# The last stretch of a fused normalise, attend, dense kernel: one tile turned to the transposed path, the last tile split over two banks, GpSimd's fourth sum moved

## The chip, the cores and the metric

The kernel runs on one core of a Trainium2 chip. The metric is the time of one execution on the device in microseconds (us), lower is better. The engines are TensorE (PE in the rows, its weight loads PEld), VectorE (DVE), ScalarE (ACT), GpSimd (POOL) and SyncE (SP), which only issues the DMAs here.

## The reference, cut to what matters

`x` is 16 images of 16 by 16 positions with 128 channels, in float32. `_gn` is a group norm (32 groups of 4 channels) over each image.

```python
def _L0(x, gamma, beta, wq, bq, wk, bk, wv, bv, wo, bo):      # attention over the 16 rows of an image
    mean, var = x.mean((1, 2)), x.var((1, 2))                 # per image and channel
    xn = (x - mean) * rsqrt(var + 1e-5) * gamma + beta
    q, k, v = xn @ wq + bq, xn @ wk + bk, xn @ wv + bv
    attn = softmax(einsum('bid,bjd->bij', rows(q), rows(k)) * 128 ** -0.5)
    out = einsum('bij,bjd->bid', attn, rows(v)) @ wo + bo
    return x + out

x1 = x + _L0(_gn(x), ...)
y  = x1 + tanh(_gn(x1) @ W + b)                               # W is 128 by 128
```

The change lies wholly in the last line: the second group norm, the dense product with `W`, `tanh`, the sum with `x1`, and the stores.

## The kernel before

The 16 images are two halves of 8. A half has 2048 positions by 128 channels and lies in the core either natural (positions on the partitions, as in memory) or transposed (channels on the partitions; tensors that end in `T`). It is cut into 4 tiles of 512 columns, k = 0 to 3, so a tile fills one PSUM bank of 128 by 512 floats. The norms work in the transposed layout, image by image: each image's share of a half has two parts, part 0 in tiles 0 and 1, part 1 in tiles 2 and 3. The normed second input is `x1hat`, the un-normed one `x1T`.

Every engine's program is written out by hand in order, with semaphores between the engines; nothing is scheduled by a tool. A wait on a semaphore therefore holds all that stands behind it on that engine. Six PSUM banks form a ring; the table `LAST_BANK` gives the bank of each late job, and `take_bank` waits until the job that had the bank before has been read. Two more banks, `own`, are used by the norms' small products and, late, by two dense tiles.

A tile of the last line of the reference goes one of two ways.

- Transposed (all four tiles of half 0): `dense_transposed` multiplies with `W` as the weights in one matmul of 512 columns; ScalarE's `tanh` adds the bias `b` per partition and writes `th`; GpSimd's `add_tanh` sums `x1T` and `th` into `th`; `output_natural` turns the sum by four transposes on TensorE; ScalarE (`O_ACT`) or VectorE (`O_DVE`) copies it to `y_nat`.
- Natural (all four tiles of half 1): `x1_natural` transposes `x1T` into a bank; `dense_bias` starts another bank with `b` by a bfloat16 matmul of three rows, and `dense` adds four matmuls whose weights are columns of `x1hat`; ScalarE's `tanh` writes `th`, and VectorE's `result` adds the two into `y_nat`. Only the last tile, (1, 3), is handled in two pieces of 256 columns by ScalarE, VectorE and the stores; its matmuls are not split.

The second norm of half 1 is the last one. Its variance goes to ScalarE for a root (`roots`, between two loads of activation tables), back to VectorE for a reciprocal and `shift` (two small tensors in, one out, line 690), and then three engines norm images by `LAST_SHARES`: in part 0 VectorE takes five images, ScalarE one, GpSimd two; in part 1 four, two and two. `dense` waits for all three (`wait_normalised`). GpSimd does its four sums of half 0 (`add_tanh`) before its share of this norm.

The stores are DMAs on SyncE's queue, one for each tile and one for each half of the last, in the order (0,0), (0,1), (0,2), (1,0), (0,3), (1,1), (1,2), (1,3); each waits for the piece of `y_nat` that it reads. The program ends when all have landed.

Of the kernel before, what the change touches and what calls it, by code (L numbers as in the profile page):

```python
# [22 lines left out]
ALU = mybir.AluOpType  # L23
# [8 lines left out]
TW = 4  # L32
# [11 lines left out]
O_ACT = (2,)  # L44
O_DVE = (0, 1, 3)
# [15 lines left out]
OWN_BANK = {("y", 1, 0): 0, ("y", 1, 1): 1}  # L61
# [3 lines left out]
LAST = [("y", 0, 0), ("y", 0, 1), ("y", 0, 2), ("y", 0, 3), ("o", 0, 0), ("x1", 1, 0), ("x1", 1, 1), ("o", 0, 1), ("x1", 1, 2),  # L65
        ("x1", 1, 3), ("o", 0, 2), ("o", 0, 3), ("y", 1, 2), ("y", 1, 3)]
LAST_BANK = [0, 1, 2, 3, 0, 4, 5, 1, 2, 3, 0, 1, 0, 4]
# [6 lines left out]
def build(nc, x, vectors, weights, bias, out):  # L74
# [4 lines left out]
    with ExitStack() as ctx:  # L79
# [90 lines left out]
        sum_pool, o_dve_read = sem("sum_pool"), sem("o_dve_read")  # L170
# [31 lines left out]
        def bank_read(stage, h, k):  # L202

            if stage == "o":
                return (read["o"], O_ACT.index(k) + 1) if k in O_ACT else (o_dve_read, O_DVE.index(k) + 1)
            if stage == "mix" and h == 1:
                return (mix_copied, 1) if k == K_POOL else (read["mix"], K + k + 1 - (k > K_POOL))
            return read[stage], (k + 1 if stage == "x1" else tile_no(h, k))
# [12 lines left out]
        def _(sp):  # L221
# [6 lines left out]
            for h, k in ((0, 0), (0, 1), (0, 2), (1, 0), (0, 3), (1, 1), (1, 2), (1, 3)):  # L228
                for i, piece in enumerate(pieces(h, k)):
                    sem_read, count = bank_read("o" if h == 0 else "x1", h, k)  # L230
# [6 lines left out]
        def _(pool):  # L237
# [94 lines left out]
            for k in range(K):  # L332
                add_tanh(0, k)
            last_normalise(x1T, x1hat)

        @block.scalar
        def _(act):
# [4 lines left out]
            def evacuate(stage, to, h, tiles=range(K)):  # L342
                for k in tiles:
                    act.wait_ge(made[stage], tile_no(h, k))
                    if stage == "q":
                        ins = act.activation(tile(to[h], k), bank(stage, h, k)[:, :], ACT.Identity, bias=u_kq[:, 0:1])  # L346
                    elif stage == "y":
                        bias_of = vec[:, B1:B1 + 1] if h == 0 else 0.0
# [3 lines left out]
                        ins = act.activation(tile(to[h], k)[:, piece], bank(stage, h, k)[:, piece], ACT.Tanh, bias=bias_of)  # L352
                    else:
                        ins = act.copy(tile(to[h], k), bank(stage, h, k)[:, :])  # L354
# [43 lines left out]

            def exponentials(h):
# [42 lines left out]
            evacuate("o", y_nat, 0, O_ACT)  # L442
            evacuate("y", th, 1)

        @block.tensor
        def _(pe):
# [108 lines left out]
            def output_natural(h, k):  # L555
                pe.wait_ge(sum_pool, k + 1)
# [6 lines left out]
            def dense(h, k):  # L563
# [4 lines left out]
                last.then_inc(made["y"], 1)  # L568

# [51 lines left out]
            x1_natural(1, 0)  # L621
            group_variance(1, 1)
            x1_natural(1, 1)
            output_natural(0, 1)
            x1_natural(1, 2)
            dense_bias(1, 0)
            x1_natural(1, 3)
            pe.wait_ge(var_done[1][1], 1)
            dense_bias(1, 1)
            output_natural(0, 2)  # L630
            dense(1, 0)
            output_natural(0, 3)
            dense(1, 1)
            dense_bias(1, 2)
            dense(1, 2)
            dense_bias(1, 3)
            dense(1, 3)

        @block.vector
        def _(dve):  # L640
# [103 lines left out]

            def output_copy(h, k):
                dve.wait_ge(made["o"], k + 1)
                dve.tensor_copy(tile(y_nat[h], k), bank("o", h, k)[:, :]).then_inc(o_dve_read, 1)

            def result(h, k):
                dve.wait_ge(made["x1"], k + 1)  # L750
# [71 lines left out]
            result(1, 0)  # L822
# [25 lines left out]
```

## Time and profile before

| what | us |
| --- | --- |
| median of 3 runs | 66.13 |
| lowest and highest of them | 65.64, 66.23 |
| the profiled execution | 66.08 |
| its span, from first to last instruction | 64.3 |
| mean granted clock of TensorE | 0.995 of full speed |

The profiled execution's time is 1.8 us longer than its span, for start and end outside the traced instructions. A row of the time line has the start, the length, the engine, the line of the kernel, the operation, what it writes and reads, shapes and count; rows of one kind that follow each other are merged, and then the length is that of the whole run of them. A float32 matmul stands as two instructions. In the chain of waits a row has the start, the length and what the end of the program waited for in that time.

### The profile page before, as it was taken

How to read it: one execution, taken by the hardware profiler on the slowest of the kernel's cores; microseconds unless marked ns; L12 is line 12 of the kernel's file. 1: busy time of each engine (PE TensorE's matmuls, PEld its weight loads, DVE VectorE, ACT ScalarE, POOL GpSimd, SP SyncE). 2: the span in 40 equal slices, each digit the busy share in tenths (PEclk: the TensorE clock that was granted, in tenths of full speed). 3: DMA queues.
4: the chain of work that ended last, by engine and by line, in shares of the span. 5: the costliest groups of instructions: out<-in, count | busy, mean ns of one | idle time of the engine just before them, and what ended most of it. 6: DMA issues, size and time to landing. Idle time of an engine off the chain costs nothing.

```text
span 64.3 us, 1221 instructions
## 1 busy us (share of the span) xinstructions
PE 58.0 (90%) x382; PEld 44.9 (70%) x382; DVE 47.2 (73%) x201; ACT 36.5 (57%) x76; POOL 37.2 (58%) x62
## 2 busy tenths in 40 slices
PE   1999989899999899999999999999999999999500
PEld 0339549497449799899844999999953775977400
DVE  0598669689899679986999543563899679976530
ACT  0703634719996089967048400869927899754400
POOL 5870030209899899301998999796077999600000
PEclk9999999999999999999999999999999999999998
DMA  0689993000000000000000000000000004084872
GB/s 0 189 222 270 314 396 120 0 0 5 0 10 0 0 0 0 0 0 5 0 0 10 5 0 0 0 0 0 0 0 5 0 0 163 0 308 177 327 255 83
DMA packets 2750, 4.61 MB, mean 72 GB/s; under 512 B 436, under 2 KB 695, under 8 KB 2743
## 3 DMA queue, kind: packets, MB, share of 16 engines
q1 hardware_dynamic: 2592, 4.52, 21.0%
q8 instruction: 3, 0.05, 0.3%
q14 instruction: 5, 0.03, 0.2%
q10 hardware_dynamic: 150, 0.01, 0.1%
HBM read 2.43 MB, written 2.10 MB: 70 GB/s over the span
## 4 chain that ended last, share of the span: by engine, by line
PE 67%; DVE 17%; ACT 7%; issue 2%; POOL 1%; DVEq 1%; POOLq 0%
PE ring L540 11%; PE ring L457 9%; PE ring L574 9%; PE ring L527 7%; PE own L516 6%; PE ring L509 5%; PE ring L553 5%; DVE stats L651 5%; PE ring L567 3%; PE own L567 3%; DVE xhat L694 3%; ACT xT L354 2%; ACT xhat L387 2%; DVE mv L657 2%; PE own L496 2%
## 5 line engine op out<-in xcount | busy, mean ns | idle before, releaser
L574 PE MATMUL ring<-idle 128*128 128x512 bf16 x23 | 7.8, 467 | 1.4 <-POOL idle L248 1.4
L293 POOL TENSOR_SCALAR base<-xT,base_affine 128x256 f32<-128x256 f32 x16 | 8.6, 553 | 0.2
L516 PEld LDWEIGHTS own<-xhat,qT 128*128 128x128 f32 x64 | 7.8, 192 | 1.0 <-issue 0.7
L516 PE MATMUL own<-xhat,qT 128*128 128x128 f32 x64 | 8.4, 280 | 0.0
L527 PE MATMUL ring<-AM,xhat 128*128 128x128 f32 x64 | 7.9, 278 | 0.0
L651 DVE BATCH_NORM_STATS2 stats<-xT 128x6 f32<-128x128 f32 x32 | 6.7, 277 | 1.5 <-ACT xT L354 1.5
L540 PE MATMUL ring<-probsT,v_nat 128*128 128x128 f32 x64 | 7.6, 277 | 0.0
L527 PEld LDWEIGHTS ring<-AM,xhat 128*128 128x128 f32 x64 | 7.5, 193 | 0.0
L540 PEld LDWEIGHTS ring<-probsT,v_nat 128*128 128x128 f32 x64 | 7.3, 192 | 0.0
L509 PE MATMUL ring<-xhat,AM 128*128 128x512 f32 x16 | 7.3, 596 | 0.0
L346 ACT ACTIVATE qT<-ring,u_kq 128x512 f32<-128x512 f32 x8 | 5.3, 694 | 3.4 <-PE ring L509 3.4
L282 POOL TENSOR_TENSOR base<-xhat 128x1024 f32<-128x1024 f32 x2 | 4.7, 2360 | 4.3 <-ACT xhat L387 4.3
L651 DVE BATCH_NORM_STATS2 stats<-x1T 128x6 f32<-128x128 f32 x32 | 6.6, 278 | 0.1
L737 DVE TENSOR_TENSOR x1T<-ring,base 128x512 f32<-128x512 f32 x7 | 4.7, 690 | 2.5 <-PE ring L540 2.2
L354 ACT COPY xT<-ring 128x512 f32<-128x512 f32 x8 | 4.4, 596 | 3.7 <-PE ring L457 3.7
L694 DVE TENSOR_SCALAR xhat<-xT,rstd,shift 128x128 f32<-128x128 f32 x18 | 5.8, 389 | 0.1
L319 POOL TENSOR_TENSOR th<-x1T,th 128x512 f32<-128x512 f32 x4 | 5.0, 1276 | 0.6 <-ACT th L352 0.6
L354 ACT COPY v_nat<-ring 128x512 f32<-128x512 f32 x8 | 4.5, 579 | 1.2 <-PE ring L527 1.1
L457 PEld LDWEIGHTS ring<-ident,x_nat 128*128 128x128 f32 x32 | 4.3, 162 | 1.1 <-issue 0.5
L509 PEld LDWEIGHTS ring<-xhat,AM 128*128 128x128 f32 x16 | 2.9, 190 | 3.1 <-issue 3.1
L574 PEld LDWEIGHTS ring<-idle 128*128 128x128 bf16 x23 | 2.6, 120 | 3.5 <-issue 1.7
L457 PE MATMUL ring<-ident,x_nat 128*128 128x128 f32 x32 | 4.9, 297 | 0.0
(119 smaller groups left out, 106.9 us busy)
## 6 DMA issues: line engine op xcount, KB each, us to landing
x_nat<-x_dram SPq DMA_DIRECT2D x8, 256.0 KB, 5.8
out_dram<-y_nat SPq DMA_DIRECT2D x7, 256.0 KB, 3.0
w_sb<-weights_dram SPq DMA_DIRECT2D x1, 320.0 KB, 5.9
out_dram<-y_nat SPq DMA_DIRECT2D x2, 128.0 KB, 2.2
b<-bias_dram ACTq DMA_DIRECT2D x1, 1.5 KB
vec<-vectors_dram ACTq DMA_DIRECT2D x1, 3.5 KB, 4.0
```

The source lines that it names most:

```text
L293: last = pool.tensor_scalar(of_image(base[h], b), of_image(xT[h], b), base_affine[h][:, 0, b:b + 1], base_affine[h][:, 1, b:b + 1], ALU.mu ...
L319: pool.tensor_tensor(tile(th[h], k), tile(x1T[h], k), tile(th[h], k), ALU.add).then_inc(sum_pool, 1)
L346: ins = act.activation(tile(to[h], k), bank(stage, h, k)[:, :], ACT.Identity, bias=u_kq[:, 0:1])
L354: ins = act.copy(tile(to[h], k), bank(stage, h, k)[:, :])
L457: last = pe.transpose(col(out_t, i), col(src[h], TW * k + i), ident[:, :])
L509: pe.matmul(o[:, :], AM[:, 0:C], tile(xhat[h], k), start=True, stop=True).then_inc(made["q"], 1)
L516: pe.matmul(o, col(qT[h], w), col(xhat[h], w), start=(w == 0), stop=(w == W - 1))
L527: last = pe.matmul(col(o, i), col(xhat[h], TW * k + i), AM[:, C:2 * C], start=True, stop=True)
L540: last = pe.matmul(col(o, i), col(v_nat[h], TW * k + i), probsT[h][:, :], start=True, stop=True)
L574: pe.matmul(o[:, :], idle[:, 0:P], idle[:, :], start=True, stop=True)
L651: last = dve.bn_stats(stats[n][h][:, b, part, :], of_part(src[h], b, part))
L694: last = dve.tensor_scalar(of_part(to[h], b, part), of_part(src[h], b, part), factor(n, h)[:, b:b + 1], shift[n][h][:, b:b + 1], ALU.mult, ...
```

## The change

Tile (1, 0), the first of half 1, goes the transposed way (`BACK` lists those tiles, `NATURAL` the other three). Its sum of `x1T` and `th` is done by VectorE, in the place where VectorE's `result(1, 0)` stood; its copy to `y_nat` by ScalarE, between the `tanh` of tile (1, 2) and that of tile (1, 3). Its store goes behind that of (1, 1), and that of (0, 3) ahead of both.

Tile (1, 3) is multiplied in two pieces of two matmuls, each with a bias matmul of its own of 256 columns, in two banks (`dense_in_two`); ScalarE's first `tanh` waits for the first piece and its second for the second.

On GpSimd the fourth sum, of tile (0, 3), stands behind its share of the last norm.

```diff
+BACK = [(0, 0), (0, 1), (0, 2), (0, 3), (1, 0)]
+NATURAL = [(1, 1), (1, 2), (1, 3)]
+SUM_POOL = [(0, 0), (0, 1), (0, 2), (0, 3)]
-O_ACT = (2,)
-O_DVE = (0, 1, 3)
+O_ACT = [(0, 2), (1, 0)]
+O_DVE = [(0, 0), (0, 1), (0, 3)]
...
-OWN_BANK = {("y", 1, 0): 0, ("y", 1, 1): 1}
+OWN_BANK = {("y", 1, 1): 0, ("y", 1, 2): 1}
...
-LAST_BANK = [0, 1, 2, 3, 0, 4, 5, 1, 2, 3, 0, 1, 0, 4]
+LAST_BANK = [0, 1, 2, 3, 0, 4, 5, 1, 2, 0, 3, 1, 0, 3, 4]
...
-            for h, k in ((0, 0), (0, 1), (0, 2), (1, 0), (0, 3), (1, 1), (1, 2), (1, 3)):
+            for h, k in ((0, 0), (0, 1), (0, 2), (0, 3), (1, 1), (1, 0), (1, 2), (1, 3)):
...
-            for k in range(K):
-                add_tanh(0, k)
+            for h, k in SUM_POOL[:3]:
+                add_tanh(h, k)
             last_normalise(x1T, x1hat)
+            add_tanh(*SUM_POOL[3])
...
                         for piece in pieces(h, k)[:-1]:
                             act.activation(tile(to[h], k)[:, piece], bank(stage, h, k)[:, piece], ACT.Tanh, bias=bias_of).then_inc(read[stage], 1)
+                            act.wait_ge(made[stage], tile_no(h, k) + 1)
...
             last_normalise(x1T, x1hat)
-            evacuate("o", y_nat, 0, O_ACT)
-            evacuate("y", th, 1)
+            output_copy(0, 2)
+            evacuate("y", th, 1, range(0, 3))
+            output_copy(1, 0)
+            evacuate("y", th, 1, range(3, K))
...
+            def dense_in_two(h, k):
+
+                wait_normalised(1, h, k)
+                for n, stage in enumerate(("y", "y_rest")):
+                    o = take_bank(stage, h, k)
+                    piece, columns = pieces(h, k)[n], range(n * TW // 2, (n + 1) * TW // 2)
+                    pe.matmul(o[:, piece], ones3[:, :], b_rows[:, columns.start:columns.stop, :], start=True, stop=False)
+                    for i in columns:
+                        last = pe.matmul(col(o, i), col(x1hat[h], TW * k + i), w_sb[:, W1], start=False, stop=(i == columns[-1]))
+                    last.then_inc(made["y"], 1)
...
+            def add_tanh(h, k):
+                dve.wait_ge(read["y"], tile_no(h, k))
+                dve.tensor_tensor(tile(th[h], k), tile(x1T[h], k), tile(th[h], k), ALU.add).then_inc(sum_dve, 1)
...
             last_normalise(x1T, x1hat, 1)
-            result(1, 0)
+            add_tanh(1, 0)
             output_copy(0, 3)
             result(1, 1)
```

On TensorE the order before, from the third set of transposes behind the small product of the variance to the end (`th` is a sum to be turned, `x1T` an un-normed tile to be turned, `b_rows` a bias; counts are of matmuls as written):

```order
L457 MATMUL ring<-ident,x1T 128x128 x4
L561 MATMUL own<-b_rows,ones 128x512
L457 MATMUL ring<-ident,x1T 128x128 x4
L561 MATMUL own<-b_rows,ones 128x512
L457 MATMUL ring<-ident,th 128x128 x4
L567 MATMUL own<-w_sb,x1hat 128x128 x4
L457 MATMUL ring<-ident,th 128x128 x4
L567 MATMUL own<-w_sb,x1hat 128x128 x4
L561 MATMUL ring<-b_rows,ones 128x512
L567 MATMUL ring<-w_sb,x1hat 128x128 x4
L561 MATMUL ring<-b_rows,ones 128x512
L567 MATMUL ring<-w_sb,x1hat 128x128 x4
```

The same stretch of TensorE's program after the change:

```order
L473 MATMUL ring<-ident,x1T 128x128 x4
L580 MATMUL own<-b_rows,ones 128x512 x2
L473 MATMUL ring<-ident,th 128x128 x4
L569 MATMUL ring<-x1hat,w_sb 128x512
L586 MATMUL own<-w_sb,x1hat 128x128 x4
L473 MATMUL ring<-ident,th 128x128 x4
L586 MATMUL own<-w_sb,x1hat 128x128 x4
L473 MATMUL ring<-ident,th 128x128 x4
L595 MATMUL ring<-b_rows,ones 128x256
L597 MATMUL ring<-w_sb,x1hat 128x128 x2
L595 MATMUL ring<-b_rows,ones 128x256
L597 MATMUL ring<-w_sb,x1hat 128x128 x2
```

One set of transposes of `x1T` and one dense tile with its bias are gone, a matmul of 512 columns and a third set of transposes of `th` have come, and the bias of (1, 2) now stands ahead of the first dense tile. The three sets of `th` here are (0, 2), (0, 3) and (1, 0).

On GpSimd the end of the program before, from the small root of half 0's second norm on:

```order
L299 TENSOR_TENSOR rstd<-var,minus_half 128x8
L305 TENSOR_SCALAR x1hat<-x1T,rstd,shift 128x8x16 x6
L331 TENSOR_TENSOR x1T<-x1T,base 128x512
L319 TENSOR_TENSOR th<-x1T,th 128x512 x4
L313 TENSOR_SCALAR x1hat<-x1T,rstd,shift 128x8x16 x4
```

And after:

```order
L306 TENSOR_TENSOR rstd<-var,minus_half 128x8
L312 TENSOR_SCALAR x1hat<-x1T,rstd,shift 128x8x16 x6
L338 TENSOR_TENSOR x1T<-x1T,base 128x512
L326 TENSOR_TENSOR th<-x1T,th 128x512 x3
L320 TENSOR_SCALAR x1hat<-x1T,rstd,shift 128x8x16 x4
L326 TENSOR_TENSOR th<-x1T,th 128x512
```

The fourth sum has gone from ahead of the four normed images to behind them.

## Rows read from the trace of the kernel before

**Rows 1.** Busy time, share of the span and instructions of each engine, whole span.

```profile
PE 58.0 (90%) x382; PEld 44.9 (70%) x382; DVE 47.2 (73%) x201; ACT 36.5 (57%) x76; POOL 37.2 (58%) x62
```

**Rows 2.** The chain that ended last, its last 9.5 us: start, length, what.

```profile
51.60 0.17 DVE spread L667
51.82 0.39 PE own L496 x2
52.20 1.36 PE ring L457 x12
...
54.79 0.59 PE ring L457 x4
55.38 0.91 PE own L567 x8
56.29 0.44 PE ring L457 x4
...
59.03 0.32 PE ring L561
59.34 1.10 PE ring L567 x8
...
60.47 0.39 ACT th L350
```

**Rows 3.** Time line of VectorE in the last norm, and its last two sums.

```profile
52.95 0.67 DVE L690 SCALAR_TENSOR_TENSOR shift<-group_mv,rstd 128x8 f32<-128x8 f32 x1
53.66 1.42 DVE L707 TENSOR_SCALAR x1hat<-x1T,rstd,shift 128x128 f32<-128x128 f32 x5
55.00 0.68 DVE L747 COPY y_nat<-ring 128x512 f32<-128x512 f32 x1
55.60 1.10 DVE L707 TENSOR_SCALAR x1hat<-x1T,rstd,shift 128x128 f32<-128x128 f32 x4
...
60.95 0.76 DVE L753 TENSOR_TENSOR y_nat<-ring,th 128x256 f32<-128x256 f32 x2 [0.50 <-ACT th L350]
```

**Rows 4.** Time line of GpSimd, its four sums and its share of the last norm.

```profile
48.64 4.95 POOL L319 TENSOR_TENSOR th<-x1T,th 128x512 f32<-128x512 f32 x4 [0.59 <-ACT th L352]
53.72 1.94 POOL L313 TENSOR_SCALAR x1hat<-x1T,rstd,shift 128x128 f32<-128x128 f32 x4
```

**Rows 5.** Time lines of VectorE and GpSimd at four earlier places.

```profile
20.63 0.72 POOL L285 TENSOR_TENSOR base<-base 128x256 f32<-128x256 f32 x1
20.68 0.69 DVE L717 SCALAR_TENSOR_TENSOR base_affine<-base_affine,cv,ones 128x8 f32<-128x8 f32 x1
...
23.61 1.08 POOL L293 TENSOR_SCALAR base<-xT,base_affine 128x256 f32<-128x256 f32 x2
23.67 1.10 DVE L694 TENSOR_SCALAR xhat<-xT,rstd,shift 128x128 f32<-128x128 f32 x2
...
27.01 0.60 DVE L694 TENSOR_SCALAR xhat<-xT,rstd,shift 128x128 f32<-128x128 f32 x2
...
41.44 0.16 DVE L690 SCALAR_TENSOR_TENSOR shift<-group_mv,rstd 128x8 f32<-128x8 f32 x1
```

**Rows 6.** Time line of ScalarE: one earlier tanh, the last table load, the last norm.

```profile
50.45 0.69 ACT L352 ACTIVATE th<-ring,vec 128x512 f32<-128x512 f32 x1 [0.17 <-PE ring L553]
...
52.70 1.28 ACT L440 ACT_TABLE_LOAD   x1
53.99 1.26 ACT L395 ACTIVATE x1hat<-x1T,shift,rstd 128x128 f32<-128x128 f32 x3
55.41 0.59 ACT L354 COPY y_nat<-ring 128x512 f32<-128x512 f32 x1 [0.16 <-PE ring L457]
```

**Rows 7.** Time line of TensorE: the four transposed dense tiles of half 0.

```profile
46.81 3.60 PE L553 MATMUL ring<-x1hat,w_sb 128*128 128x512 f32 x8
```

**Rows 8.** The last store's issue; DMA rate of 60 to 61 us (last number, GB/s).

```profile
61.78 0.44 SPq L232 DMA_DIRECT2D out_dram<-y_nat  x1
...
60.00:61.00 1.00, 0.43 (x4) 0.24 (x3) 0.50 (x2) 0.53 (x2) 0.00 (x0) 1.00 1.04 379
```

More of the change, by code:

```diff
@@ L169, in build @@
         mask_done = sem("mask_done")
-        sum_pool, o_dve_read = sem("sum_pool"), sem("o_dve_read")
+        sum_dve, sum_pool, o_dve_read = sem("sum_dve"), sem("sum_pool"), sem("o_dve_read")
         mix_copied, pool_added = sem("mix_copied"), sem("pool_added")
@@ L204, in bank_read @@
             if stage == "o":
-                return (read["o"], O_ACT.index(k) + 1) if k in O_ACT else (o_dve_read, O_DVE.index(k) + 1)
+                return (read["o"], O_ACT.index((h, k)) + 1) if (h, k) in O_ACT else (o_dve_read, O_DVE.index((h, k)) + 1)
+            if stage == "x1":
+                return read["x1"], NATURAL.index((h, k)) + 1
             if stage == "mix" and h == 1:
                 return (mix_copied, 1) if k == K_POOL else (read["mix"], K + k + 1 - (k > K_POOL))
-            return read[stage], (k + 1 if stage == "x1" else tile_no(h, k))
+            return read[stage], tile_no(h, k)
         def pieces(h, k):
@@ L347, in evacuate @@
                     elif stage == "y":
-                        bias_of = vec[:, B1:B1 + 1] if h == 0 else 0.0
+                        bias_of = vec[:, B1:B1 + 1] if (h, k) in BACK else 0.0
                         for piece in pieces(h, k)[:-1]:
                             act.activation(tile(to[h], k)[:, piece], bank(stage, h, k)[:, piece], ACT.Tanh, bias=bias_of).then_inc(read[stage], 1)
+                            act.wait_ge(made[stage], tile_no(h, k) + 1)
                         piece = pieces(h, k)[-1]
-                        ins = act.activation(tile(to[h], k)[:, piece], bank(stage, h, k)[:, piece], ACT.Tanh, bias=bias_of)
+                        source = bank("y_rest", h, k) if len(pieces(h, k)) > 1 else bank(stage, h, k)
+                        ins = act.activation(tile(to[h], k)[:, piece], source[:, piece], ACT.Tanh, bias=bias_of)
                     else:
@@ L397, in last_normalise, with output_copy @@
                     last.then_inc(norm_act[1][1], 1)
+            def output_copy(h, k):
+                act.wait_ge(made["o"], BACK.index((h, k)) + 1)
+                act.copy(tile(y_nat[h], k), bank("o", h, k)[:, :]).then_inc(read["o"], 1)
             def exponentials(h):
@@ L555, in output_natural @@
             def output_natural(h, k):
-                pe.wait_ge(sum_pool, k + 1)
+                if (h, k) in SUM_POOL:
+                    pe.wait_ge(sum_pool, SUM_POOL.index((h, k)) + 1)
+                else:
+                    pe.wait_ge(sum_dve, 1)
                 transposes("o", th, h, k)
@@ L620, in _ @@
             group_means(1, 1)
-            x1_natural(1, 0)
+            x1_natural(1, 1)
             group_variance(1, 1)
-            x1_natural(1, 1)
+            x1_natural(1, 2)
             output_natural(0, 1)
-            x1_natural(1, 2)
-            dense_bias(1, 0)
             x1_natural(1, 3)
+            dense_bias(1, 1)
             pe.wait_ge(var_done[1][1], 1)
-            dense_bias(1, 1)
+            dense_bias(1, 2)
             output_natural(0, 2)
-            dense(1, 0)
+            dense_transposed(1, 0)
+            dense(1, 1)
             output_natural(0, 3)
-            dense(1, 1)
-            dense_bias(1, 2)
             dense(1, 2)
-            dense_bias(1, 3)
-            dense(1, 3)
+            output_natural(1, 0)
+            dense_in_two(1, 3)
         @block.vector
```

10 lines of the change are left out of this document (5 added, 5 removed).

## The prediction

> **What bounds the kernel now.** The busy shares come first: TensorE is busy for 90% of the span, the next engine for 73% [rows 1]. That is a mean over the kernel, so the stretch that is changed is read in the chain of waits, from the end backwards [rows 2]. It runs over TensorE without a gap from 51.82 to 60.45 us, then over ScalarE's first half of the last `tanh`, then over VectorE's two half sums, which end at 60.95 + 0.76 = 61.71 [rows 3]; the last store is issued at 61.78 [rows 8]. From 61.71 to the end of the span at 64.3 is 2.6 us of store and end. So each 0.1 us by which VectorE's last half sum comes earlier is 0.1 us of the time, as long as the stores keep up.
>
> TensorE's chain hides a second one that is nearly as late. VectorE's `shift` takes 0.67 us from 52.95, its first five normed images end at 53.66 + 1.42 = 55.08, and the first dense tile of half 1, which needs them, ends its eight passes from 55.38 on in the chain [rows 2, 3]. Work taken off TensorE ahead of that tile alone buys little; the norm must come earlier too.
>
> **The norm comes 0.51 us earlier.** The same `shift` on tensors of the same size took 0.16 us at 41.44, and 0.67 at 52.95 [rows 3, 5]. What differs is GpSimd: its four sums run from 48.64 to 53.59, and the slow `shift` ends at 53.62, 0.03 behind them [rows 3, 4]. An earlier pair shows the same: a small operation of VectorE from 20.68 ends at 21.37, GpSimd's sum from 20.63 at 21.35 [rows 5]. VectorE's operation with two inputs from SBUF waits for GpSimd's to end. With the fourth sum behind the norm, GpSimd is idle from about 52.37 (three sums of 4.95 / 4 = 1.24 us), so I take `shift` at 0.16: 53.11 instead of 53.62. VectorE's five images then end at 54.57, GpSimd's four at 53.72 - 0.51 + 1.94 = 55.15. ScalarE gains nothing: its table load ends at 53.98, its images at 55.25 [rows 6], which is before the second part is asked for and before 54.57 for the single image of part 0.
>
> **TensorE's own account.** Taken out: four transposes of `x1T` (0.44, as the chain's set at 56.29), a bias (0.32) and four dense products of two passes each (0.91), 1.67 us [rows 2]. Added: a matmul of 512 columns, of which four took 3.60 us with 0.16 of that beside the next work, so 0.86 each [rows 7], and four transposes, 0.44; 1.30 us. The balance is -0.37. The place of the first dense tile: three sets of transposes end at 52.20 + 1.36 = 53.56, two biases follow at 0.32 each and a set at 0.59 [rows 2], 54.80. The norm at 54.57 is just in time, so tile (1, 0) ends at 55.66 and tile (1, 1) at 56.57; the old chain had its second dense tile end at 56.73 + 0.89 = 57.62. So far 1.05 us is won.
>
> **What is late next.** Two things give much of it back. The transposes of (0, 3) now wait for GpSimd's fourth sum: 55.15 + 1.28 = 56.43, against TensorE ready at about 56.41. That costs 0.07 at most, and the set ends at 57.08. The fourth sum's other effect is on VectorE. Its second share of the norm, four images in 1.10 us [rows 3], starts 0.51 earlier, at 55.09, and would end at 56.19. But now GpSimd's sum runs from 55.15 to 56.43 right across it. VectorE's norming of images (`tensor_scalar`, from SBUF to SBUF) takes 0.60 us for two with GpSimd idle; beside GpSimd's operations at 23.61, of 0.54 us each, two took 1.10, one for each operation of GpSimd's [rows 5]. So these wait as well. No row shows such an image beside a sum of 1.28 us; the bounds are nothing (the images go on at 0.26, end 56.19), and all four behind the sum (the first ends at 56.51, three more at 0.26: 57.28). I take the second, since the small operations in rows 3 and 5 waited to the end of a sum of this kind. In the old order there was no such meeting: the four images came after GpSimd had finished at 55.66 [rows 4].
>
> The Trainium skill's page "SBUF — State Buffer", section "Who interferes with whom", has VectorE and GpSimd share one pair of ports, locked for a whole instruction by whoever issues first, and counts `tensor_scalar` among those that can take it. By that the first image, issued at 55.09, would go ahead, the sum would run from 55.42 to 56.70 and the other three images to about 57.3: the same end by another order. The pair at 23.61 agrees with it; no run here has yet shown the order of these two.
>
> From 57.28 the sum is: 0.05 for the semaphore (51.77 to 51.82 in the chain); tile (1, 2), whose eight passes from a standing start I put at 1.08, a little under the 1.10 behind a bias [rows 2]; 58.41. Transposes of (1, 0), 0.44; 58.85. What they turn is ready: ScalarE's `tanh` of (1, 0), 0.69 behind its copy of (0, 2), 0.59 [rows 6], ends near 56.5, and VectorE's sum, behind the four images from about 57.2, takes some 0.6 to 0.76 (a copy of as many columns 0.68, two half sums 0.76 [rows 3]); done by 58.0, hidden by 0.2 us at the least. VectorE's copy of (0, 3) and `result(1, 1)` queue behind it, 0.6 each in steady pace, to about 59.0. The second piece's bank waits for `result(1, 1)`, and asks at 59.6: hidden by 0.6.
>
> **The last tile in two.** Before, bias and eight passes took 0.32 + 1.10 = 1.42 [rows 2]. Now two biases of half the width, each between 0.16 (half) and 0.32 (no saving); I take 0.21, since weights and start do not shrink. Each piece is 0.21 + 0.65 = 0.86, so the first is ready at 59.71 and the second at 60.57: the split itself costs 0.30 of TensorE's time. What it gives comes behind: before, from TensorE's end at 60.45, two half tanhs and two half sums took 1.26; now the second tanh starts at once: 0.02 + 0.39 + 0.09 + 0.42 = 0.92. Net gain 0.04, between -0.18 and +0.14 for the bias's bounds. ScalarE's copy of (1, 0) runs 58.96 to 59.54, between two tanhs, done before 59.71. VectorE ends at 60.57 + 0.92 = 61.49.
>
> **The sum.** 61.71 - 61.49 = 0.22 us earlier. The stores: the last six leave from 58.4 on, 1.31 MB, 3.5 us at the 379 GB/s of [rows 8]: 61.9, and less than 1 us more for the start, against a last issue at 61.56 and an end 2.5 us behind it, as now. They keep up, without much to spare; at 300 GB/s they would take 4.4 us and eat the gain. SyncE's new order follows that in which the tiles are made, so no store holds an earlier one. From 66.08, the profiled execution, 0.05 under the median of the runs, **65.85 us**.
>
> **The rivals.**
>
> 1. *The images are not held by the sum.* Then tile (1, 2) starts at 57.08, and everything behind it follows TensorE: 57.99, 58.43, 59.29, 60.15, VectorE at 61.07, gain 0.64: 65.45. For it: beside GpSimd's own images at 53.72 VectorE's five took 1.42, 0.28 each, hardly more than alone. Against it: the pair at 23.61, and `shift` itself [rows 3, 5].
> 2. *Slower: VectorE keeps GpSimd out.* If VectorE's four images in a row hold off the sum instead, it starts at 56.19 and ends at 57.47, the transposes of (0, 3) start at 57.52, and from there to VectorE's end is 4.59 (61.07 - 56.48 in the first rival): 62.11, 0.40 later than now, 66.5. The change loses from the point where the fourth sum ends after 57.07. For it: GpSimd's images beside VectorE's took 0.49 each, and 0.54 for twice the width without. Against: every wait in rows 3 and 5 is VectorE's.
> 3. *`shift` isn't freed.* If its 0.67 us has another cause, all in the main case from the norm on is 0.51 later: VectorE at 62.00, 66.35. Against it stands the row at 41.44.
>
> **How the numbers follow.** Main case 0.52, first rival 0.25, second 0.10, third 0.06; 0.07 for what isn't listed. The range takes in the first rival with some spread of runs below it and the most of the second and third: 65.25 to 66.45. A measurement of this kernel tells about 1% from no change, 0.66 us. The main case (0.28 under the median) is within it; of the first rival (0.68 under) half is beyond; of the second and third, at 0.3 to 0.4 over the median, little is. That gives faster 0.18, same 0.75, slower 0.07.
>
> **What would show it.** In the changed profile: `shift` at 0.16; VectorE's five images ending near 54.6; GpSimd's fourth sum near 55.15 to 56.45; four images of 1.1 us stretched to about 2.1 and ending near 57.3 (or 1.1, for the first rival); a gap of some 0.25 on TensorE ahead of tile (1, 2), put down to VectorE; two pieces of 0.8 to 0.95 at the end; one half tanh and one half sum behind TensorE's end. I am wrong if the stretch of the images is missing, if the fourth sum ends after 57, or if the last store waits on the queue and not on VectorE.

## The result: no gain, and a loss of half a per cent to one

| | before | after |
| --- | --- | --- |
| median, us | 66.21 (20 runs) | 66.44 (20 runs) |
| lowest to highest, us | 65.64 to 66.74 | 66.14 to 68.16 |
| profiled execution, us (its span) | 66.08 (64.3) | 66.20 (64.4) |
| ratio of the times, 95% interval | | 1.0058 [1.0032, 1.0084] |
| the same, a second set of 6 runs | | 1.0106 [1.0052, 1.0160] |

The ratios leave out runs that lie over 1.5% above the fastest of their kernel, and a value that is read from the profile of such a run stands in round brackets below. The forecast was 65.85, a gain of 0.4% on the median of 66.13 that was known then; the kernel became slower by 0.6%. That is within the 1% that a measurement of this kernel is taken to tell, but it came twice.

Below, times are mostly counted from the start of VectorE's last `spread` operation, the first row of [rows 2], since the program ahead of it is the same in both kernels and starts it at another time in each execution. It starts at 51.60 in the profile of before and at 51.31 in that of after. The chain of waits of the changed kernel answers to [rows 2]:

```profile
51.31 0.16 DVE spread L695
...
52.66 0.18 DVE shift L718
...
52.87 1.43 DVE x1hat L735 x5
54.30 0.60 DVE y_nat L779
54.89 2.08 DVE x1hat L735 x4
...
57.02 1.16 PE own L586 x8
58.18 0.44 PE ring L473 x4
58.62 0.21 PE ring L595
58.83 0.64 PE ring L597 x4
59.47 0.21 PE ring L595
59.68 0.66 PE ring L597 x4
...
60.36 0.39 ACT th L362
...
60.77 0.42 DVE y_nat L785
```

The chain has moved from TensorE to VectorE in its middle: `shift`, five images, a copy, four images, and only then the dense tile (1, 2) at 57.02. It ends with VectorE's last half sum at 60.77 + 0.42 = 61.19, which is 9.88 behind `spread`; before it was 61.71 - 51.60 = 10.11 [rows 2, 3]. So VectorE is done 0.23 us earlier, as forecast. The time lines of VectorE and GpSimd in the last norm answer to [rows 3, 4]:

```profile
52.66 0.17 DVE L718 SCALAR_TENSOR_TENSOR shift<-group_mv,rstd 128x8 f32<-128x8 f32 x1
52.87 1.43 DVE L735 TENSOR_SCALAR x1hat<-x1T,rstd,shift 128x128 f32<-128x128 f32 x5
...
54.82 2.15 DVE L735 TENSOR_SCALAR x1hat<-x1T,rstd,shift 128x128 f32<-128x128 f32 x4
...
52.94 1.94 POOL L320 TENSOR_SCALAR x1hat<-x1T,rstd,shift 128x128 f32<-128x128 f32 x4 [0.87 <-DVE shift L718]
54.85 1.27 POOL L326 TENSOR_TENSOR th<-x1T,th 128x512 f32<-128x512 f32 x1
```

`shift` is short, and the second group of images is 2.15 us long instead of 1.10, stretched over GpSimd's sum. What came behind VectorE is another matter. The last six stores of the changed kernel, (0,3), (1,1), (1,0), (1,2) and the two halves of (1,3), are issued at 58.20, 58.79, 59.32, 59.69, 60.44 and 61.23. The view of the DMA issues has for each of them, in this order, the size and the time in us from issue to landing:

```profile
out_dram<-y_nat SPq DMA_DIRECT2D x1, 256.0 KB, 2.7
out_dram<-y_nat SPq DMA_DIRECT2D x1, 256.0 KB, 2.9
out_dram<-y_nat SPq DMA_DIRECT2D x1, 256.0 KB, 3.0
out_dram<-y_nat SPq DMA_DIRECT2D x1, 256.0 KB, 3.2
out_dram<-y_nat SPq DMA_DIRECT2D x1, 128.0 KB, 3.1
out_dram<-y_nat SPq DMA_DIRECT2D x1, 128.0 KB, 2.8
```

So they land at 60.9, 61.7, 62.3, 62.9, 63.5 and 64.0, one every 0.5 to 0.8 us, whatever the spacing of their issues. Before, the last two halves, issued at 61.41 and 61.78, took this:

```profile
out_dram<-y_nat SPq DMA_DIRECT2D x1, 128.0 KB, 2.2
out_dram<-y_nat SPq DMA_DIRECT2D x1, 128.0 KB, 2.2
```

The last landing is thus at 61.78 + 2.2 - 51.60 = 12.4 behind `spread` before, and at 61.23 + 2.8 - 51.31 = 12.7 after: 0.3 us later although VectorE is 0.2 earlier. That is the size of the loss, 0.58% of 66.2 = 0.38 us. The table of windows shows the transfers of the changed kernel (last number of a row the rate in GB/s, the one ahead of it the busy share of the DMA engines); it answers to the DMA row of [rows 8]:

```profile
58.00:59.00 1.00, 1.00 (x9) 0.71 (x8) 0.85 (x3) 0.78 (x2) 0.00 (x0) 1.00 0.06 23
59.00:60.00 1.00, 1.00 (x8) 0.76 (x8) 0.62 (x2) 0.67 (x2) 0.00 (x0) 1.00 1.00 363
60.00:61.00 1.00, 0.32 (x3) 0.13 (x2) 0.64 (x2) 0.38 (x1) 0.00 (x0) 1.00 1.07 313
61.00:62.00 1.00, 0.00 (x0) 0.00 (x0) 0.20 (x1) 0.00 (x0) 0.00 (x0) 1.00 1.04 341
62.00:63.00 1.00, 0.00 (x0) 0.00 (x0) 0.00 (x0) 0.00 (x0) 0.00 (x0) 1.00 0.88 284
63.00:64.00 1.00, 0.00 (x0) 0.00 (x0) 0.00 (x0) 0.00 (x0) 0.00 (x0) 0.69 0.08 14
```

Idle to 59, then full for four microseconds. In the profile of before, tile (1,0) was stored at 57.74, and the late stores had gaps to catch up in; its rows beside the one in [rows 8]:

```profile
58.00:59.00 1.00, 1.00 (x9) 0.88 (x9) 0.96 (x2) 0.26 (x1) 0.00 (x0) 1.00 0.46 168
59.00:60.00 1.00, 1.00 (x8) 0.77 (x8) 0.29 (x2) 0.60 (x1) 0.00 (x0) 1.00 0.61 221
...
61.00:62.00 1.00, 0.00 (x0) 0.00 (x0) 0.71 (x2) 0.13 (x1) 0.00 (x0) 1.00 0.80 285
62.00:63.00 1.00, 0.00 (x0) 0.00 (x0) 0.00 (x0) 0.00 (x0) 0.00 (x0) 1.00 0.72 237
```

### The profile page after: what moved, and what is told of

It is laid out like the page before. It is cut to its first block, busy times and chain, and to the rows that moved or that the text cites. A ratio compares the mean times of both kernels' runs of the same rounds, so it can differ in the third digit from the quotient of the medians.

```text
span 64.4 us, 1211 instructions
## 1 busy us (share of the span) xinstructions
PE 57.7 (90%) x376; PEld 44.1 (69%) x376; DVE 47.7 (74%) x201; ACT 37.0 (58%) x77; POOL 37.2 (58%) x62
## 4 chain that ended last, share of the span: by engine, by line
PE 58%; DVE 25%; ACT 7%; issue 3%; POOL 1%; DVEq 0%; POOLq 0%
PE ring L556 11%; PE ring L604 9%; PE ring L543 7%; PE own L532 6%; DVE x1hat L735 5%; PE ring L569 5%; PE ring L525 5%; DVE stats L679 5%; PE ring L473 5%; DVE xhat L722 3%; ACT xT L364 2%; ACT xhat L397 2%; DVE mv L685 2%; PE ring L597 2%; DVE y_nat L779 2%
## 5 line engine op out<-in xcount | busy, mean ns | idle before, releaser
L569 PE MATMUL ring<-x1hat,w_sb 128*128 128x512 f32 x10 | 4.7, 600 | 0.0
```

The source lines that it names most:

```text
L569: pe.matmul(o[:, :], w_sb[:, W1], tile(x1hat[h], k), start=True, stop=True).then_inc(made["y"], 1)
```

## The experiments

The account to be tested, theory A in the expectations: the engines gain what was forecast, and the queue of late stores eats it, because tile (1,0) now leaves at 59.32 (8.0 behind `spread`) instead of 57.74 (6.1). Rival B has the last store slow for a reason of its own, or, in most expectations, VectorE's end alone deciding; rival C has the loss on the engines, in one part of the change; rival D has the kernel before held by its stores as well. Times are ratios to the kernel before, run beside it. VectorE's end and the last landing are from each kernel's one profile, counted from `spread`.

| kernel | ratio [95%] | VectorE's end | last landing |
| --- | --- | --- | --- |
| before | 1 | 10.11 | 12.36 |
| after | 1.0058 [1.0032, 1.0084] | 9.88 | 12.67 |
| after, ScalarE copies (0,3) | 1.0026 [0.9982, 1.0070] | 9.89 | 12.40 |
| after, store of (1,0) left out | 0.9990 [0.9953, 1.0027] | 9.88 | 11.88 |
| before, stores bunched | 1.0201 [1.0154, 1.0248] | 10.11 | 13.65 |
| after, fourth sum first | 1.0073 [1.0028, 1.0118] | (9.91) | (13.4) |
| before, only the sum moved | 0.9981 [0.9947, 1.0016] | 10.50 | 12.80 |
| the same again | 1.0051 [1.0014, 1.0088] | 10.49 | 12.87 |
| before, only the split | 1.0012 [0.9979, 1.0046] | 10.02 | 12.33 |
| before, only the tile | 1.0046 [1.0009, 1.0083] | 10.02 | 12.45 |
| after, fourth sum last | 0.9963 [0.9924, 1.0002] | (9.48) | (13.01) |
| the same again | 0.9974 [0.9927, 1.0021] | (9.48) | (12.96) |
| fourth sum first, (0,3) early | 1.0019 [0.9973, 1.0064] | 9.92 | 12.65 |
| before, store of (1,0) left out | 0.9980 [0.9944, 1.0016] | 10.11 | 12.31 |
| after, three stores left out | 0.9894 [0.9857, 0.9930] | (9.87) | (11.77) |
| before, the same three left out | 1.0017 [0.9985, 1.0050] | 10.11 | 12.33 |
| (0,3) early and (1,0) early | 1.0107 [1.0061, 1.0152] | 9.91 | 12.74 |
| after again | 1.0106 [1.0052, 1.0160] | (9.88) | (13.6) |
| after, last tile in one store | 1.0017 [0.9978, 1.0056] | 9.87 | 12.36 |
| that, and ScalarE copies (0,3) | 0.9990 [0.9951, 1.0029] | 9.88 | 12.35 |

**Less or later in the queue.** First three kernels in which VectorE ends when it did (9.89, 9.88, 10.11) and the store queue is changed. In the first, ScalarE copies (0,3) in VectorE's place.

```diff
-O_ACT = [(0, 2), (1, 0)]
-O_DVE = [(0, 0), (0, 1), (0, 3)]
+O_ACT = [(0, 2), (0, 3), (1, 0)]
+O_DVE = [(0, 0), (0, 1)]
```

> The changed kernel, with the copy of tile (0, 3) done by ScalarE between the tanh of (1, 1) and that of (1, 2), where it is idle from 57.07 to 58.22, and not by VectorE. Theory A (the stores are the bound: the last 1.31 MB leave in one bunch from 58.20 on and keep the DMA engines full to 62.6): the stores of (0, 3) and (1, 1) go out some 0.55 us earlier, at 57.65 and 58.2, VectorE's last half sum stays where it is, and the time falls by 0.4 to 0.55 us, to a ratio of 0.997 to 1.000 against the kernel before. Rival B (the store behind the last half sum is slow for a reason of its own, such as a single DMA engine held up): no change, 1.006.

Measured 1.0026 [0.9982, 1.0070]. The store of (0,3) leaves 0.6 us earlier and the last one lands at 12.40 instead of 12.67. The direction fits, but the ratio lies above the 0.997 to 1.000 that theory A gave, and the interval holds both no loss and the loss.

```diff
-for h, k in ((0, 0), (0, 1), (0, 2), (0, 3), (1, 1), (1, 0), (1, 2), (1, 3)):
+for h, k in ((0, 0), (0, 1), (0, 2), (0, 3), (1, 1), (1, 2), (1, 3)):
```

> The changed kernel with the store of tile (1, 0) left out, 256 KB of the last 1.31 MB; all else as it was. Theory A: the bunch ends about 0.5 us earlier, so that the last store ends some 2.2 us behind its issue again and not 2.8; the time falls by 0.4 to 0.6 us, a ratio of 0.997 to 1.000 against the kernel before. Rival B: no change, 1.006.

Measured 0.9990 [0.9953, 1.0027]: the loss is gone once the late store of (1,0) is. That another store of the row, left out, would have done less was not tried.

```diff
-for h, k in ((0, 0), (0, 1), (0, 2), (1, 0), (0, 3), (1, 1), (1, 2), (1, 3)):
+for h, k in ((0, 0), (0, 1), (0, 2), (1, 1), (1, 0), (0, 3), (1, 2), (1, 3)):
```

> The kernel before, with the stores of (1, 0) and (0, 3) put behind that of (1, 1) on the queue, so that the last 1.31 MB leave in one bunch from 59.07 on; nothing else is changed, and VectorE's last half sum still ends at 61.71. Theory A: 1.31 MB at 364 GB/s from 59.93 on end at 63.5 and land near 64.5, 0.5 us later than now: a ratio of 1.006 to 1.010. Rival B: no change, within 1.002.

Measured 1.0201 [1.0154, 1.0248]. This is the kernel before with nothing changed but the order of three stores; VectorE ends at 10.11 as it did, and the time is 2% longer, at least twice what theory A had expected. Its last four stores took, from issue to landing:

```profile
out_dram<-y_nat SPq DMA_DIRECT2D x1, 256.0 KB, 3.8
out_dram<-y_nat SPq DMA_DIRECT2D x1, 256.0 KB, 3.8
out_dram<-y_nat SPq DMA_DIRECT2D x1, 128.0 KB, 3.3
out_dram<-y_nat SPq DMA_DIRECT2D x1, 128.0 KB, 3.5
```

A half store that takes 2.2 us in the kernel before takes 3.5 behind a queue, and the last landing is 1.3 us later. That late stores alone can cost more than this change is about is thereby shown.

**One part alone.** The fourth sum ahead of the norm again, in the changed kernel; then each part of the change alone in the kernel before.

```diff
-            for h, k in SUM_POOL[:3]:
+            for h, k in SUM_POOL:
                 add_tanh(h, k)
             last_normalise(x1T, x1hat)
-            add_tanh(*SUM_POOL[3])
```

> The changed kernel with GpSimd's fourth sum back ahead of its share of the last norm; the other two parts of the change stay. Both theories: shift takes 0.67 us again, VectorE's four images of part 1 take 1.1 and not 2.08, and end about 0.5 us earlier than in the changed kernel in spite of the late start; tile (1, 2) no longer waits for them. Theory A: the store of (0, 3) goes out some 0.2 us earlier and the time falls by 0.2 us, a ratio of 1.002 to 1.004. Rival B: only VectorE's end counts, which comes 0.05 us earlier: 1.005.

Measured 1.0073 [1.0028, 1.0118], no better and no worse than the changed kernel, where theory A had a small gain (1.002 to 1.004); `shift` is back at 0.66 us and VectorE's four images at 1.10, and VectorE ends at the same 9.9. What the freed `shift` gave, the held images take.

```diff
-            for k in range(K):
+            for k in range(K - 1):
                 add_tanh(0, k)
             last_normalise(x1T, x1hat)
+            add_tanh(0, K - 1)
```

> The kernel before with one part of the change alone: GpSimd's fourth sum behind its share of the last norm. Theory A: shift takes 0.16 us and the norm starts 0.5 us earlier, but TensorE was not waiting for it and gains nothing; the transposes of (0, 3) now wait for the sum (56.48 in place of 56.13), which puts all behind them 0.35 us later, and VectorE's four images stretch to 2.1 us beside the sum. VectorE's last half sum ends 0.35 us later, at the old spacing of the stores: a ratio of 1.004 to 1.007. Rival C (the move of the sum is the gain in the change and another part the loss): 0.995 or less.

Measured 0.9981 [0.9947, 1.0016], a miss: the profile shows VectorE 0.39 us later (10.50), and the times showed nothing. It was run again:

> The kernel before with only the fourth sum moved, a second time. Its first profile had the last store land 0.44 us later than in the kernel before (12.80 against 12.36), which is 0.7%, and its times did not show it (0.998). Theory A, that the last landing sets the time: 1.004 to 1.008, and the first result was chance. Rival: 0.996 to 1.000 again; then differences of 0.4 us between profiles of two kernels don't carry over to their times one to one, and no step of the explanation may rest on a profile alone.

The second time 1.0051 [1.0014, 1.0088], with a profile equal to the first within 0.1 us. TensorE stands still there for the sum, as the end of GpSimd's row and the releaser in brackets show:

```profile
55.52 1.26 POOL L319 TENSOR_TENSOR th<-x1T,th 128x512 f32<-128x512 f32 x1
...
56.83 0.44 PE L458 MATMUL ring<-ident,th 128*128 128x128 f32 x2 [0.18 <-POOL th L319]
```

The two results overlap only at 1.0014 to 1.0016. By the second the profile carries over to the time; the first stays unexplained, and single ratios here are not to be read closer than some 0.4%.

```diff
-            dense_bias(1, 3)
-            dense(1, 3)
+            dense_in_two(1, 3)
```

> The kernel before with one part of the change alone: the last tile multiplied in two pieces in two banks. Theory A: TensorE ends 0.3 us later, VectorE's last half sum 0.05 us earlier, the store of the first half leaves 0.6 us earlier, the DMA engines are not full here: 0.998 to 1.001. Rival C (the second bias and bank are the loss): 1.004 or more.

Measured 1.0012 [0.9979, 1.0046]: alone the split can't be told from no change, with VectorE's end at 10.02 and the last landing at 12.33; the interval just reaches rival C's 1.004.

```diff
+BACK = [(0, 0), (0, 1), (0, 2), (0, 3), (1, 0)]
+NATURAL = [(1, 1), (1, 2), (1, 3)]
...
-for h, k in ((0, 0), (0, 1), (0, 2), (1, 0), (0, 3), (1, 1), (1, 2), (1, 3)):
+for h, k in ((0, 0), (0, 1), (0, 2), (0, 3), (1, 1), (1, 0), (1, 2), (1, 3)):
```

> One part of the change alone: tile (1, 0) the transposed way, its stores' order included; GpSimd's fourth sum ahead of the norm and the last tile whole, as before. Theory A: TensorE is done some 0.25 us earlier, and VectorE's last half sum too, but the stores of the last 1.31 MB leave in one bunch from about 58.1 on, in the order of the changed kernel, and the end does not come earlier: 1.002 to 1.007. Rival B (only VectorE's end counts): 0.996 to 0.998.

Measured 1.0046 [1.0009, 1.0083], as theory A had it, with VectorE 0.09 us earlier than before (some 0.25 was expected) and the last landing 0.09 later. Of the three parts this one has its interval wholly above 1, but so has the second set of the sum alone, and a landing 0.09 us later is 0.14% and not 0.46%. That the transposed tile is the part that loses is not shown.

**The other side of the images.** GpSimd's fourth sum waits for VectorE's sum of (1,0), so that it meets no image; the transposes of (0,3) stand between the two pieces of (1,3), ScalarE copies it, and its store leaves ahead of the last half.

```diff
+            pool.wait_ge(sum_dve, 1)
             add_tanh(*SUM_POOL[3])
...
-            output_natural(0, 3)
             dense(1, 2)
...
                 for n, stage in enumerate(("y", "y_rest")):
+                    if n == 1:
+                        output_natural(0, 3)
```

> The changed kernel with GpSimd's fourth sum held back until VectorE has done its images and its sum of (1, 0); the transposes of (0, 3) stand between the two pieces of the last tile, ScalarE copies (0, 3), and its store leaves ahead of the last half. Theory A: VectorE's four images take 1.1 us, TensorE has no wait ahead of (1, 2), VectorE's last half sum ends 0.35 us earlier than in the changed kernel, and the stores start at (1, 1) near 57.7 and are spread out up to the end: 0.988 to 0.996 against the kernel before. Rival B: 0.990. If the fourth sum is late for the transposes between the two pieces (it should end near 58.4, asked for at 58.7), 1.000.

Measured 0.9963 [0.9924, 1.0002], where theory A had 0.988 to 0.996. VectorE's four images take 1.10 us again with `shift` still at 0.17, and TensorE goes from (1,1) to (1,2) without a gap, 16 passes in one row of the chain of waits:

```profile
55.34 1.10 PE ring L571 x2
56.43 1.78 PE own L588 x16
58.22 0.44 PE ring L475 x4
```

These rows are of the second run of this kernel:

> The version that holds the fourth sum until VectorE has done its sum of (1,0), a second time. VectorE's last half sum ends at 9.5, 0.4 us ahead of the changed kernel's. Theory A: without a store issue that is held up, the six late stores land one behind another from about 8.9 on, the last near 12.4, as in the kernel before: 0.996 to 1.002, so the gain of VectorE is lost in the stores. Rival B: 0.990 to 0.994.

Measured 0.9974 [0.9927, 1.0021]. VectorE ends at 9.48, 0.63 us or 1% earlier than in the kernel before; at most 0.8% reaches the time, and no change is inside both intervals. In both profiles one store's issue took 1.2 us (the last section has more on such issues), so the landings near 13.0 may be later than those of other runs.

**Earlier stores.** The fourth sum ahead of the norm, and tile (0,3) turned and copied before (1,1) is multiplied:

```diff
-            dense(1, 1)
             output_natural(0, 3)
+            dense(1, 1)
             dense(1, 2)
...
-            add_tanh(1, 0)
             output_copy(0, 3)
+            add_tanh(1, 0)
```

> The changed kernel with GpSimd's fourth sum ahead of the norm again, the transposes of (0, 3) directly behind the first dense tile and VectorE's copy of it directly behind its four images. Theory A: VectorE's last half sum ends as in the changed kernel (the two differ by 0.03 us from the variance on), but the store of (0, 3) leaves 1.2 us earlier, and only 1.05 MB are left for the bunch, from 0.3 us later on: the store behind VectorE's end takes 2.0 to 2.3 us and not 2.8, and the time is 0.994 to 0.998 of the kernel before. Rival B: 1.006, as the changed kernel.

Measured 1.0019, a miss: the store of (0,3) leaves 1.0 us earlier and the last landing stays at 12.65. The five stores behind it still leave from 7.5 to 9.9 and still land one behind another, so emptying the queue ahead of them was of no use to the last landing; the interval holds no loss and half a per cent. The next version turns (1,0) ahead of (1,2) too, stores it ahead of (1,1), and has ScalarE copy both tiles:

```diff
             dense(1, 1)
-            dense(1, 2)
+            half_bias(1, 3, 0)
             output_natural(1, 0)
+            dense(1, 2)
             dense_in_two(1, 3)
```

> The version with GpSimd's four sums ahead of the norm and tile (0,3) turned right behind the first dense tile, with one thing more: tile (1,0) is turned ahead of the dense tile (1,2) and not behind it, ScalarE copies (0,3) and (1,0), and the store of (1,0) goes ahead of that of (1,1). From the squared deviations of VectorE, the point from which the tails of all kernels here are counted, its store should leave at about 7.3 us instead of 8.0, that of (1,2) at about 8.9 instead of 8.4, and VectorE's last half sum should end at 9.9 as it did. Theory A (the stores land one behind another, a whole tile 0.65 to 0.8 us and a half 0.35 to 0.65 behind the one before it once they queue, and the time goes by the last landing): the last store lands near 12.3 instead of 12.65; 0.3 to 0.5% under the version it is made from, so 0.996 to 1.000 of the kernel before. Rival B (VectorE's end decides): as the version it is made from, 1.002.

Measured 1.0107, a miss again. The store of (1,0) leaves at 7.5 and not 8.0, but (1,2) is made later and leaves at 9.2 instead of 8.4, so it and the two halves now queue; the halves took 2.8 and 2.7 us. Work that is done earlier at one place made the last three stores later.

**The store queue out of the way.** The controls leave stores out: in the kernel before the one of (1,0), and in both kernels those of (0,3), (1,1) and (1,0).

> The kernel before with the store of tile (1, 0) left out. Theory A in its simple form (the stores bound the changed kernel alone): the engines of the DMA have room here, and the time stays within 0.997 to 1.001. Rival D (the kernel before is held by its stores as well in many executions): 0.996 or less.

> The changed kernel with the stores of (0, 3), (1, 1) and (1, 0) left out; all computing stays. With the DMA engines free the last store ends some 2.0 us behind VectorE's last half sum: theory A has 0.990 to 0.994 against the kernel before, and 0.23 us (0.0035) under the run of the kernel before with the same stores left out. Rival B: above 1.000.

> The kernel before with the stores of (0, 3), (1, 1) and (1, 0) left out; all computing stays. Theory A in its simple form: 0.997 to 1.000, since its stores were hardly in the way. Rival D: 0.994 or less.

Measured 0.9980 and 1.0017 in the kernel before, whose tail is not set by these stores, and 0.9894 [0.9857, 0.9930] in the changed one. With room in the queue the change is a gain of about 1%. Between the last two it is 1.2%, where 0.35% was expected. The three stores that are left at the end of the changed kernel took, from issue to landing:

```profile
out_dram<-y_nat SPq DMA_DIRECT2D x1, 256.0 KB, 2.6
out_dram<-y_nat SPq DMA_DIRECT2D x1, 128.0 KB, 2.1
out_dram<-y_nat SPq DMA_DIRECT2D x1, 128.0 KB, 1.9
```

The last half takes 1.9 us here, against 2.2 before, where two halves leave 0.37 us apart, and 2.8 after. So the split's spacing of the halves was worth 0.3 us more than VectorE's end shows, and the queue took all of it: the last landing is at 11.77 here and at 12.33 in the kernel before with the same stores left out.

**The last tile in one store.** The queue's last two items are half stores, which land 0.65 and 0.48 us behind the one ahead in the changed kernel. Here both are one store, issued only when the second half is summed:

```diff
-for i, piece in enumerate(pieces(h, k)):
-    sp.wait_ge(sem_read, count + i)
-    sp.dma_start(tile(out_n[h], k)[:, piece], tile(y_nat[h], k)[:, piece])
+sp.wait_ge(sem_read, count + len(pieces(h, k)) - 1)
+sp.dma_start(tile(out_n[h], k), tile(y_nat[h], k))
```

> The changed kernel with the last tile stored by one DMA when both its halves are summed, not by two; its engines do what they did, so VectorE's last half sum ends at 9.9 from the squared deviations, later than which the last store cannot leave. Theory A (the stores land one behind another, and the two half stores, of shorter packets, land 0.65 and 0.48 us behind the one before them): the store of (1,2) lands at 11.5 as in the changed kernel, and a whole tile issued at 9.9 lands 2.4 us after its issue, at 12.3 instead of 12.7. Ratio to the kernel before 0.997 to 1.003. Rival B (VectorE's end decides, and the stores are no queue): a store that starts only when the whole tile is there lands later, not earlier; a half store that meets nothing lands 1.9 us after its issue, a whole one 2.4, so 0.5 us is lost: 1.012 to 1.018.

Measured 1.0017 [0.9978, 1.0056], as the account by the queue had it and under the rival's 1.012 to 1.018. Engines as in the changed kernel, the last half sum at 61.04 + 0.42 - 51.59 = 9.87; the issue at 61.49 in the time line, and its landing:

```profile
61.49 0.33 SPq L238 DMA_DIRECT2D out_dram<-y_nat  x1
...
out_dram<-y_nat SPq DMA_DIRECT2D x1, 256.0 KB, 2.5
```

It lands at 64.0 - 51.59 = 12.4. A store of twice the size that starts 0.8 us later than the first half did lands 0.3 us earlier than the second half did. The halves move in packets of 1 KB and whole tiles in packets of 2 KB; whether that is why was not tried.

> The same, and ScalarE copies tile (0,3), so that its store leaves 0.6 us earlier and the queue has more slack. Theory A: the last landing is bound by the last store's own 2.4 us, at 12.3, as in the run beside it; a store issue that is held up has more room here: 0.995 to 1.002. Rival B: as the run beside it, 1.012 to 1.018.

Measured 0.9990 [0.9951, 1.0029], as expected: the last landing is the same 12.35.

**The changed kernel again.**

> The changed kernel a second time, on the same chip as the other three. Theory A: 1.003 to 1.008 as at first, with the last store 2.7 us or more behind VectorE's last half sum. If it is under 1.001, the loss at first was one of chip or chance.

Measured 1.0106 [1.0052, 1.0160]: more than the 1.003 to 1.008 expected, and clearly a loss.

No version that stores everything beats the kernel before beyond its interval. Both versions with one last store land where it lands, 12.36, and can't be told from it; the version with the fourth sum last has the lowest two ratios of those that store everything.

## Why the prediction was wrong

Its engine side held to 0.1 us at each step, counted from `spread` (forecast, then measured). That the end fits to 0.01 is in part luck, since small misses cancel.

- **`shift` is freed**: 0.16, 0.17. VectorE's five images end at 2.97, 2.99. It is GpSimd's sum that held it: in every kernel with the sum ahead `shift` takes 0.66 to 0.68 us, in every one with the sum behind 0.17.
- **The fourth sum**: ends at 4.83, 4.81. Tile (0,3)'s transposes end at 5.48, 5.56.
- **The images are held**: end at 5.68, 5.66. With the sum out of the way (fourth sum last) the four take 1.10, so the first rival's condition does not hold here, though its price was about right: VectorE's end 9.48 there, where it said 61.07 - 51.60 = 9.47. The image that waited had started first: its row begins at 54.82 and is 1.38 us long, the sum's begins at 54.85. The Trainium skill's page "SBUF — State Buffer", section "Who interferes with whom", has whoever issues first take the shared ports. By that rule the sum would have begun 0.33 us later; the measurement decides, and the order of the starts did not tell here who waits. GpSimd's own fourth image still ran until 52.94 + 1.94 = 54.88, which may be why; that was not tried. The same section of the Trainium skill has the one that waits blocked for the other's whole instruction. The four images agree with that, 2.15 us instead of 1.10.
- **The gap ahead of tile (1,2)**: 0.25; TensorE was ready at 56.87 and began at 57.02, so 0.15. The tile's own passes took 1.16 and not 1.08.
- **Two pieces**: 0.86 each; 0.85 and 0.87. TensorE's end: 8.97; 60.34 - 51.31 = 9.03.
- **VectorE's end**: 9.89, 9.88. From TensorE's end on it took 0.85, where the sum had 0.92; that makes up for TensorE being 0.06 late.

**The step that failed** is the one on the stores: "They keep up, without much to spare", with "an issue at 61.56 and an end 2.5 us behind it, as now". The issue was on time: 61.23 - 51.31 = 9.92 against 61.56 - 51.60 = 9.96. What stands behind it was not: the span ended 64.4 - 61.23 = 3.2 us behind the issue and not 2.5. The store landed 2.8 us behind its issue, where it took 2.2 before, and 1.9 with three stores ahead of it left out.

The step priced 1.31 MB at 379 GB/s from 58.4 on, 3.5 us, added less than 1 us for the start, and so had the transfers done by 62.9, over 1 us ahead of 64.06, the end that it expected. It took that distance for room. Measured, the first of these stores was issued at 58.20, the DMA engines stood almost idle until 59.0, and then moved 363, 313, 341 and 284 GB/s in four stretches of 1 us, 325 in the mean: 4.0 us for 1.31 MB, and a share of 0.08 is left behind 63. The last landing, at 64.0, is up to 1 us behind that. So there was no room: the time between the last bytes and the landing comes on top of the transfers, and in this full queue a store landed behind the one ahead and not by its own issue. The text had the price of a lower rate, 4.4 us at 300 GB/s that "eat the gain", and set it aside; the mean rate lay between the two. With the values measured here the step would have read: first issue 58.4, 2.7 us to its landing, five stores behind it in 3.1 us, 64.2, which is later than the 64.0 of before.

The likeliest cause is a part of the change that the prediction named only as an order: the store of (1,0) went from 6.1 to 8.0 behind `spread`, from a place with gaps behind it into a row of six. The prediction followed each engine through the move by terms of 0.05 us, and gave the DMA engines, whose busy share is near 1 there, one sum.

Its first sentence on this had the right condition ("as long as the stores keep up"), and what was to show it wrong, "if the last store waits on the queue and not on VectorE", is what happened. The second rival's mechanism, VectorE keeping GpSimd out, did not occur: the sum ended at 4.81 and not after 5.47.

Shown: that the late stores take the gain (bunching alone, with VectorE's end unchanged, costs 2%; with three stores left out the same engines gain 1%, and the kernel before gains nothing by that; with one last store in place of two halves no loss can be told). Not shown: which part of the change loses, since the tile alone (1.0046) and the second set of the sum alone (1.0051) lose alike. Nor is it shown that the lateness of (1,0) counts and not the length of the row, since leaving its store out takes away both. Open: why the sum moved alone cost nothing in one set of runs and 0.5% in another.

## What to carry to other kernels

Where the end of a program is its last stores, give the DMA engines a row of their own in the sum: list the issues, let each store land at the later of its own time and the one ahead, and ask what each moved tile does to that list. A tile that can be stored early had better stay early, even if making it later is cheaper for the engine that bounds the chain; and the last pieces should be few and spaced, as the versions with one last store and with three stores left out suggest. By the Trainium skill's page "DMA: Bandwidth & Descriptors", section "Issuing engines are not separate DMA queues", issuing some of them from another engine would save only the time of the issue, since all DMAs run on the same 16 engines; no run here tried it.

## What the runs showed of the hardware

**A fetch of instructions can hold a store's issue.** Each profile has one fetch of 16 KB in the last stretch, at another place in each (1.6 to 7.4 us behind `spread`); it takes one DMA engine 0.9 to 1.9 us. In the profile of before it fell into 57.5 to 58.9, 5.7% of 16 engines over 1.4 us, or 1.28 us of one:

```profile
q8 instruction: 1, 0.02, 5.7%
```

In that window SyncE's issue of (0,3) took 0.84 us, not the 0.33 of others:

```profile
58.34 0.84 SPq L232 DMA_DIRECT2D out_dram<-y_nat  x1
```

The same with ScalarE's copy of (0,3), and in the second run of the sum moved alone:

```profile
55.70 1.35 SPq L239 DMA_DIRECT2D out_dram<-y_nat  x1
```

```profile
58.86 1.18 SPq L232 DMA_DIRECT2D out_dram<-y_nat  x1
```

In nine of the twenty profiles an issue took 0.84 to 1.4 us, each time one that began inside such a fetch, 0.4 to 0.6 us behind the issue ahead of it; it ended 0.2 to 0.4 us after the fetch. The stores behind it then leave in a bunch. Before, gaps follow and nothing is lost; in the changed kernel none do. An issue inside a fetch with none close ahead was not held: the one of (1,0) at 57.74, before, took 0.33. The profile of the changed kernel's second set is of a run of 67.96 us and has such an issue, and there the last landing is at 13.6 and not 12.7:

```profile
59.72 1.36 SPq L239 DMA_DIRECT2D out_dram<-y_nat  x1
```

`spread` starts 0.9 us later there as well, so a held issue can be only about half of what that run lost. That it makes the others of up to 68.16 us was not tried. The loss in the first profile has no such issue, and its fetch, from 4.5 to 6.2 behind `spread`, does not explain it: with one last store the fetch lies at 4.6 to 6.5 and the last landing at 12.36, with the fourth sum first and (0,3) early at 1.9 to 3.4 and 12.65.

**The work ahead varies more than the change.** `spread` starts at 51.3 to 52.2 us in the twenty profiles though the program ahead of it is the same but for line numbers, while from there to VectorE's end two executions of one kernel agree within 0.02 us. The change can therefore be read in the profile to 0.1 us and in the times only to some 0.3.
